# Rows of the bands and values dealt to the partitions with a step of four

**Profiler page.** The page is one execution under the profiler, slowest core; times in us unless marked ns, Lnnn a source line. Parts: engine busy times, 40 slices in busy tenths (PEclk is TensorE's granted clock), DMA queues, the critical chain, the costliest instruction groups (busy, mean ns, idle before and its releaser), DMA issues. The chain is left out here.

```text
span 8273.3 us, 228444 instructions
## 1 busy us (share of the span) xinstructions
PE 5998.2 (73%) x90930; PEld 4803.2 (58%) x90930; DVE 4638.5 (56%) x9786; ACT 3099.5 (37%) x6125; POOL 2061.9 (25%) x1847
## 2 busy tenths in 40 slices
PE   5763444444444576777769989979688888886999
PEld 3442333333333343444449988667477777775999
DVE  5774555555565475555546651212466666666666
ACT  2332232322333123555532221111366666665222
POOL 3445555555554231000001110000111111111111
PEclk7876665666666698999989995656799999998999
DMA  3326676676666421000011111332300000001111
GB/s 94 92 66 96 109 108 110 111 105 107 107 111 105 84 90 41 23 23 23 23 32 43 40 42 26 55 71 30 82 15 15 15 15 15 15 15 29 38 42 38
DMA packets 653934, 476.34 MB, mean 58 GB/s; under 512 B 486904, under 2 KB 608413, under 8 KB 642863
## 3 DMA queue, kind: packets, MB, share of 16 engines
q1 hardware_dynamic: 653167, 466.02, 29.0%
HBM read 297.03 MB, written 181.69 MB: 58 GB/s over the span
## 5 line engine op out<-in xcount | busy, mean ns | idle before, releaser
L1158 PE MATMUL sa_y_ps<-sa_band,sa_v 62*32 62x56 f32 x50176 | 805.8, 280 | 1152.3 <-issue 771.8
L1158 PEld LDWEIGHTS sa_y_ps<-sa_band,sa_v 62*32 62x32 f32 x50176 | 690.6, 133 | 1301.3 <-issue 1300.0
L812 POOL TENSOR_TENSOR sa_part<-sa_hat,sa_hatm 112x400 f32<-112x400 f32 x1008 | 1052.2, 1081 | 1001.2 <-DVE sa_hatm L974 1001.2
L985 DVE TENSOR_TENSOR sa_wt_ps<-sa_wt_ps,sa_part 112x400 f32<-112x400 f32 x1008 | 581.9, 577 | 583.4 <-ACT sa_wt_ps L1097 564.5
L1548 ACT ACTIVATE m_hT<-m_hp,m_b 128x448 f32<-128x448 f32 x504 | 320.0, 635 | 751.8 <-PE m_hp L102 541.9
L1112 ACT ACTIVATE sa_yT<-sa_y_ps 128x224 f32<-128x224 f32 x112 | 40.0, 357 | 1480.5 <-PE sa_y_ps L1158 1480.5
L100 PE MATMUL m_yp<-m_w_high,m_h_high 128*112 128x256 f32 x1792 | 506.6, 283 | 0.0
L102 PE MATMUL m_yp<-m_w_high,m_h_low 128*112 128x256 f32 x1792 | 502.9, 281 | 0.0
L101 PE MATMUL m_yp<-m_w_low,m_h_high 128*112 128x256 f32 x1792 | 502.5, 280 | 0.0
L100 PE MATMUL sp_g_ps<-sp_x_high,sp_wq_high 128*128 128x260 f32 x1176 | 403.6, 343 | 120.4 <-ACT sp_kB L2915 105.4
L2915 ACT ACTIVATE sp_kB<-sp_g_ps,sp_bq 32x260 f32<-32x260 f32 x784 | 365.9, 467 | 31.6 <-PE sp_g_ps L102 24.2
(11 more groups left out here) (248 smaller groups left out, 14765.3 us busy)
## 6 DMA issues: line engine op xcount, KB each, us to landing
sa_band<-sheets SPq DMA_DIRECT2D x448, 154.0 KB
sheets<-sa_wt SPq DMA_DIRECT2D x224, 171.5 KB
sa_band<-sheets SPq DMA_DIRECT2D x224, 112.0 KB
m_xt<-one SPq DMA_DIRECT2D x56, 448.0 KB
two<-m_yo SPq DMA_DIRECT2D x56, 448.0 KB
sa_band<-sheets SPq DMA_DIRECT2D x224, 98.0 KB
om<-fr_oms SPq DMA_DIRECT2D x14, 1512.0 KB, 6.9
sa_om<-om SPq DMA_DIRECT2D x112, 189.0 KB, 6.1
```

Source lines behind the costliest of these rows:

```text
L812: pool.tensor_tensor(part[:, two, k].rearrange("p s (t g) -> p s t g", g=GROUPS), gx.to_broadcast(shape), gy.to_broadcast(shape), ALU.mult ...
L985: v.tensor_tensor(patch(k), patch(k), part[:, q % 2, k], ALU.add).then_inc(tapped, 1)
L1158: ins = pe.matmul(y_ps[2 * GC * s:2 * GC * (s + 1), q % 2, b, c * SIDE:(c + 1) * SIDE], v_cols[rows, (q + dx) % RING, at:at + 2 * GC], ban ...
```

**Timings so far.**

| what | value |
|---|---|
| time, median of 3 runs (lowest to highest) | 8288.52 us (8283.89 to 8290.74) |
| time of the profiled execution | 8274.92 us |
| its span | 8273.3 us |
| PE, DVE, ACT, POOL busy in the span | 73%, 56%, 37%, 25% |
| first and last matmul of a sampled column | start at 707.7 us and 2806.1 us |
| ScalarE's takes of a column, waiting for PE | 1480.5 us in 112 waits |

**Computes.**

```python
xp = x @ w_in + b_in
offset = x1 @ w_off + b_off
mask = softmax((x1 @ w_mask + b_mask).reshape(B, H, W, G, K), axis=-1)
px = gx + dx + off[..., 0]
py = gy + dy + off[..., 1]
for cx, cy in ((x0, y0), (x0 + 1, y0), (x0, y0 + 1), (x0 + 1, y0 + 1)):
    wgt = (1 - abs(pxf - cx)) * (1 - abs(pyf - cy))
    acc = acc + (wgt * valid)[..., None] * take(xg, cy * W + cx)
out = (acc * mask).reshape(B, H * W, K, G, GC).sum(axis=2)
y = out.reshape(B, H, W, C) @ w_out + b_out
```

**Change tried.** A piece of 16 source rows, which went to 16 neighbouring partitions, goes to every fourth partition of its image's 64: row 16a + i of an image to partition 4i + a. The pieces alternate between the images. The values are dealt in the same way; since one piece has one start partition, the 64 rows of an image take four transfers in place of one, so a column's values take eight transfers in place of two. The matmuls contract over 64 partitions in place of 62; rows 62 and 63 have zeros in the band. The sheets in DRAM are as before.

```diff
@@ -252,7 +252,7 @@
-                for b, p0, y0, y1 in pieces():
+                for b, a, p0, y0, y1 in pieces():
@@ -522,6 +522,7 @@
+STEP = APART // PIECE
@@ -529,10 +530,16 @@
 def pieces():
 
-    for b in range(2):
-        for p0 in range(0, APART, PIECE):
+    for a in range(STEP):
+        for b in range(2):
+            p0 = a * PIECE
             y0, y1 = max(0, p0 - SPAN + 1), min(SIDE, p0 + PIECE)
-            yield b, p0, y0, y1
+            yield b, a, p0, y0, y1
+
+
+def comb(b, a):
+
+    return slice(b * APART + a, (b + 1) * APART, STEP)
@@ -698,10 +705,11 @@
             def load_v(h, c, slot):
-                for b in range(2):
-                    first = (((c + h * WIDE) * 2 + b) * WIDE) * C
-                    sp.dma_start(v_sb[b * APART:(b + 1) * APART, slot, :, 0:GC],
-                                 bass.AP(xp.tensor, first, [[C, APART], [GC, GROUPS], [1, GC]])).then_inc(v_ready[slot], 16)
+                for a in range(STEP):
+                    for b in range(2):
+                        first = ((((c + h * WIDE) * 2 + b) * WIDE) + a * PIECE) * C
+                        sp.dma_start(v_sb[comb(b, a), slot, :, 0:GC],
+                                     bass.AP(xp.tensor, first, [[C, PIECE], [GC, GROUPS], [1, GC]])).then_inc(v_ready[slot], 16)
@@ -717,9 +725,9 @@
-                for b, p0, y0, y1 in pieces():
+                for b, a, p0, y0, y1 in pieces():
                     first = (q % 2) * SHEET + (b * APART + p0) * LINE + y0 * ROW
-                    sp.dma_start(band[b * APART + p0:b * APART + p0 + PIECE, q % 2, y0:y1].rearrange("p y e -> p (y e)"),
+                    sp.dma_start(band[comb(b, a), q % 2, y0:y1].rearrange("p y e -> p (y e)"),
                                  bass.AP(sheets.tensor, first, [[LINE, PIECE], [1, (y1 - y0) * ROW]])).then_inc(band_ready[q % 2], 16)
@@ -1154,7 +1162,7 @@
-                                rows = slice(b * APART, b * APART + WIDE)
+                                rows = slice(b * APART, (b + 1) * APART)
@@ -1166,7 +1174,7 @@
-                pe.wait_ge(v_ready[slot], ((n - h * CHUNKS) + (q + dx) // RING + 1 + before) * 32)
+                pe.wait_ge(v_ready[slot], ((n - h * CHUNKS) + (q + dx) // RING + 1 + before) * (2 * STEP * 16))
```

**Forecast.** No compute engine was taken to fill the sampling stage; DMA engines were busiest at 70%, with values waiting behind the band. A net 1.2 us over 112 columns gave 134 us, hence 8150 us, range 7970 to 8340.

**Effect.** Change in run time: +1.4%.

The change makes the kernel slower: 8400.99 us (median of 4 runs, 8391.4 to 8406.84) against 8288.57 us, a ratio of 1.0135 with a 95% interval of 1.0118 to 1.0153. The profiled execution took 8396.91 us, and its span of 8395.3 us is 122.0 us above that of before.

A forecast was written before the change was run, and what follows sets the result against it.

The forecast's parts named there:

- the step relieves the DMA engines: Band reads in the sampling stage: sixteen engines writing sixteen neighbouring partitions hold each other up; the step should relieve it.
- the band would then drain about 3 us sooner: Each sampled column: the band's transfers finish 3 us sooner, so values waiting for its bytes land earlier.
- the sum: Per sampled column: band 3 us sooner, half to two thirds lost, gain 1.0 to 1.5 us; 1.2 us taken.
- "fully busy" band read: Sampling stage: DMA engines fully busy at 158 GB/s during a band read, against some 290 GB/s at full share in attention.
- half to two thirds of this, 1.5 to 2 us, would be lost to six more issues: SyncE's queue per column: six issues at 0.57 us, 3.4 us, mostly beside the draining band, delay the last value transfer.
- The price of the other side: Band drains no faster, SyncE's queue is the chain, 3.4 us delay 59 columns: 200 us more, 8490 us; slower 0.30.
- The waiting of 379.1 us: TensorE's waits for a value column in the sampling stage: 59 waits, taken as 3.4 us of each column.

**Why the prediction was wrong.**

A column of TensorE's work needs its band (the sampling weights, eight transfers) and its last column of values. The main cause: SyncE issues every transfer of the stage from one queue, and the six more value transfers per column filled it. With the band's step kept and the values put back to two transfers the kernel took 8073.58 us; with eight value transfers and the step, 8400.99 us. So the eight transfers cost 327 us, more than the 207 us that the step gains (the kernel before took 8280.62 us beside that run).

**That the step relieves the DMA engines** was right. Their share of the stage fell from 0.70 to 0.41, and to 0.49 with the step and two value transfers; with the new order alone it stayed at 0.69. The Trainium skill (SBUF — State Buffer, Door 1: The DMA port swizzle) lets the bits 2 to 4 and 6 of the partition choose the port, so that a step of four reaches more ports than 16 neighbours. By that rule the step changes the ports that a transfer reaches and the order of the transfers does not; the shares agree with it, but no run shows a port.

**That the band would then drain about 3 us sooner,** and TensorE wait so much less for values, was right in direction and too large. With the step and two value transfers the values landed 3.5 us after their issue in place of 6.9 us, so they no longer queue behind the band as they did. But the eight band transfers come off the queue more slowly, each issue 0.59 us in place of 0.42 us; that term, 8 x 0.17 = 1.4 us per column, was missing from the sum. Where TensorE waited for values, the wait ended 12.8 us after the band's first issue before, and 11.5 us after it with the step and two value transfers (medians, from the timelines): 1.3 us sooner, not 3. The "fully busy" band read that this step of the prediction went by was the busiest of five neighbouring ones (shares of 0.79 to 1.07).

**That half to two thirds of this, 1.5 to 2 us, would be lost to six more issues, most of them beside the draining band,** is the step that failed. With eight value transfers the wait ended 14.7 us after the band's first issue, 3.2 us later than with two. The prediction priced the issues at 3.4 us and hid most of it beside the transfers; it did not add up the queue. Values took 7.0 us of SyncE per column in place of 2.3 us, bands 1.6 us more, and the offsets' issue, which used to stand behind the band, gave back 3.6 us. That is 2.7 us more, and SyncE had had 2.8 us per column to spare, 315 us in which it waited for ScalarE to evict the next weights; after, it waited 3 us in all. With the slack gone the last value came late in every column: TensorE's wait for values inside the stage rose from 319.1 to 778.0 us. Six transfers of 2 KB that nothing reads, added to the run with the step and two value transfers, brought back 262 of the 327 us, so it is in the main the issues and not the cut values. The Trainium skill (DMA: Bandwidth & Descriptors, Rules for kernel authors) advises to coalesce small transfers, since under 64 KB one pays mostly overhead. Of such overhead the trace shows the issue: a value transfer of 16 KB took 567 ns on SyncE's queue, one of 64 KB 571 ns.

**The price of the other side** had the right mechanism with a wrong condition. The prediction let SyncE's queue become the chain only if the band drained no faster, at 8490 us. It became the chain although the DMA engines were relieved. The cut alone, without the step, measured 8437.87 us: it costs 157 us there and 327 us with the step. The band's slower issue had used up part of the slack by then (198 us of waiting for the eviction left in place of 315 us), which fits; no run separates it.

**The waiting of 379.1 us** that was to be won contained 60.0 us ahead of the first column, when TensorE has nothing to do. Inside the stage it was 319.1 us, 2.8 us per column and not 3.4 us.

**Two things were left out of the sum.** The buffer of the values is filled twice, seven columns in a row, and nothing hides that: the first fill's issues took 19.1 us longer, and the wait between the halves went from 15.7 to 39.3 us. These 43 us are about a third of the 122 us between the spans. On the other side the prediction took TensorE's "issue" time (idle time with no visible cause) as a fixed part of its column, and it fell from 771.8 to 457.5 us; with the step and two value transfers it was 536.1 us. That 236 us, with 34 us less of busy time and less 70 us of more waiting for values (389 us inside the stage), makes the 200 us by which the step alone shortens the stage. So the step gained where the prediction had no term, and nothing by a shorter wait for values.

**What to carry to other kernels.**

Before cutting a transfer for the sake of the DMA engines, add up the issuing queue per turn of the loop, waits included: here the issue cost by the transfer and its form and not by its bytes, and the slack was what is written as that queue's waits for others. Take the cost of the issue from the new form of transfer, as a step over the partitions raised it here. And keep a layout change apart from the transfers that it forces: here the layout was worth 207 us and its eight value transfers cost 327 us.

**What the runs showed of the hardware.**

- A step of four over the partitions, in pieces of 16 rows, cut the busy time of each DMA engine in the stage from 1469 us to 931 us (0.49 of 1899 us, values in two transfers), for the same bytes. Here sixteen neighbouring partitions were the dearer target.
- The step has a price at the issue: 590 ns in place of 420 ns for a band transfer of 98 to 154 KB. For the values of 16 rows it has none (592 ns neighbouring, 567 ns stepped).
- Cutting the values in four, without a step, also lowered the DMA share, from 0.70 to 0.58 (1299 us of engine time in place of 1469 us). Why was not tried.
- TensorE's pauses named "issue", which the timeline shows between runs of the sampled columns' matmuls, shrink with the load of the DMA engines: 805.3 us (order alone) and 771.8 us at shares of 0.69 and 0.70, 672.5 us at 0.58, 536.1 us at 0.49, 467.4 us at 0.44, 457.5 us at 0.41. That longer waits for values merely cover them does not fit: with eight values alone TensorE waited 589 us for values inside the stage and paused 672.5 us, with the step and two values 389 us and 536.1 us. The profile has a DMA queue of kind "instruction" on the same engines (below, in the stage after: packets, MB, share of 16 engines; before, the same packets and bytes), which would explain it; that is argued, not shown.

```profile
q8 instruction: 413, 6.77, 1.3%
```
